# A graph network's edge loop: stores of the count matrix issued by GpSimd instead of ScalarE, and the next tile's differences placed among them

## What was changed

The seven stores of a tile's counts are no longer issued by ScalarE but by GpSimd, in order, each after the waits for its batches that it had before. In GpSimd's program for tile b the sums of tile b - 2 come first, then four stores of tile b - 1, then the differences for tile b + 1, then the last three stores. Before, the differences of tile b came at the head of tile b; now only those of tile 0 do.

```diff
             with pool.If(fast == 1):
+                def differences(b, par):
+                    pool.wait_ge(dst_in[par], 8 * CPT * (b - par) + 16 * CPT)
+                    late(pool, dst_ready, 2 * b - 2)
+                    for h in range(2):
+                        pool.tensor_tensor(rel[:, par, h, :, :], dst_w[:, par, h, :, :],
+                                           base[:, bass.ds(b * CPT, CPT)].unsqueeze(2).to_broadcast([P, CPT, CK]),
+                                           ALU.subtract).then_inc(rel_ready, 1)
+
+                def store_rows(st, at, store):
+
+                    last = min(2 * store + 1, NBATCH - 1)
+                    cols = slice(store * 8 * P, (tiles_of(last)[-1] + 1) * P)
+                    wait_copied(pool, st, 2 * store)
+                    if last != 2 * store:
+                        wait_copied(pool, st, last)
+                    pool.dma_start(count_rows[at, cols], rowsT[:, store % 4, 0:cols.stop - cols.start]
+                                   ).then_inc(rows_out[store % 4], 16)
+
                 def tile(b, par, windows, turns, node, attend):
-                    if windows:
-                        pool.wait_ge(dst_in[par], 8 * CPT * (b - par) + 16 * CPT)
-                        late(pool, dst_ready, 2 * b - 2)
-                        for h in range(2):
-                            pool.tensor_tensor(rel[:, par, h, :, :], dst_w[:, par, h, :, :],
-                                               base[:, bass.ds(b * CPT, CPT)].unsqueeze(2).to_broadcast([P, CPT, CK]),
-                                               ALU.subtract).then_inc(rel_ready, 1)
+                    if isinstance(b, int) and b == 0:
+                        differences(b, par)
+                    if turns:
+                        at = rows_of(pool, b - 1)
                     if node:
                         ...
                         pool.tensor_tensor(aggr[:, :], aggr[:, :], sums[:, 3, :], ALU.add).then_inc(aggr_s, 1)
+                    if turns:
+                        for store in range(4):
+                            store_rows(b - 1, at, store)
+                    if windows and not (isinstance(b, int) and b == NT - 1):
+                        differences(b + 1, 1 - par)
+                    if turns:
+                        for store in range(4, NSTORE):
+                            store_rows(b - 1, at, store)
@@ scalar, rows(st, par, batch) @@
                         act.activation(rowsT[:, buf, half:half + len(tiles) * P], tp[:, (par + batch) % 2, 0:len(tiles) * P],
                                        ACT.Copy).then_inc(tp_used, 1)
-                    if batch % 2 == 1 or batch == NBATCH - 1:
-                        cols = slice(store * 8 * P, (4 * batch + len(tiles)) * P)
-                        wait_copied(act, st, 2 * store)
-                        if batch % 2 == 1:
-                            wait_copied(act, st, batch)
-                        act.dma_start(count_rows[bass.ds(st * P, P), cols], rowsT[:, buf, 0:cols.stop - cols.start]
-                                      ).then_inc(rows_out[buf], 16)
```

## The program it belongs to

```python
def _L0_gnn_ref(h, edge_attr, src, dst, W1, b1, W2, b2, eps):
    m = h[src] + edge_attr
    aggr = jax.ops.segment_sum(m, dst, num_segments=N_NODES)
    hidden = jax.nn.relu(aggr @ W1 + b1)
    mlp_out = hidden @ W2 + b2
    return (1.0 + eps[0]) * h + mlp_out

def _L1_gnn_ref(embeds, qW, kW, vW, rows, cols):
    q = (embeds[rows] @ qW).reshape(e, HEADS, dh)
    k = (embeds[cols] @ kW).reshape(e, HEADS, dh)
    v = (embeds[cols] @ vW).reshape(e, HEADS, dh)
    scores = jnp.clip(jnp.einsum('ehd,ehd->eh', q, k), -10.0, 10.0)
    exp_s = jnp.exp(scores)
    norms = jax.ops.segment_sum(exp_s, rows, num_segments=nvar)[rows]
    w = exp_s / (norms + 1e-08)
    res = jax.ops.segment_sum(w[:, :, None] * v, rows, num_segments=nvar).reshape(nvar, d)
    return embeds + res

h = jnp.maximum(_layernorm(x, axis=-1), 0.0)
x = x + _L0_gnn_ref(h, edge_attr_96, src, dst, ...)
h = jnp.maximum(_layernorm(x, axis=-1), 0.0)
x = x + _L1_gnn_ref(h, L1_gnn_qW, L1_gnn_kW, L1_gnn_vW, src, dst)
```

## Where the time went without the edit

| | |
|---|---|
| time, median of 3 runs | 3056.19 us (3055.84 to 3062.16) |
| the profiled execution's own time, its span | 3059.69 us, 3057.9 us |
| busy: TensorE, VectorE, ScalarE, GpSimd (whole span) | 73%, 89%, 74%, 52% |
| edge loop, 700 to 1030 us (330 us): TensorE busy | 289.94 us |
| same stretch: VectorE, ScalarE, GpSimd busy | 274.12, 221.11, 37.55 us |
| same stretch: DMA share, rate, granted clock | 0.80, 276 GB/s, 1.00 |
| stores of 512 KB, issued by ScalarE: number, us from issue to landing | 294, 3.1 |
| loads of destinations, issued by SyncE: number, us to landing | 196, 3.4 |

### Its profile

One profiled execution on the slowest core, in us unless ns is written; L12 is line 12 of the kernel. 1 busy time (PEld: TensorE's weight loads), 2 busy tenths in 40 slices (PEclk: granted clock), 3 DMA queues, 4 the chain that ended last, 5 costly groups with the idle time before them and its releaser, 6 DMA issues. The chain is left out here.

```text
span 3057.9 us, 73312 instructions
## 1 busy us (share of the span) xinstructions
PE 2223.5 (73%) x23141; PEld 1055.9 (35%) x23141; DVE 2729.4 (89%) x3788; ACT 2266.5 (74%) x3445; POOL 1598.4 (52%) x941
## 2 busy tenths in 40 slices
PE   4398888888888866667666666666666666666666
PEld 3277777777777731111111111111111111111111
DVE  5788888888888859999999999999999999999998
ACT  0266666666666658888888887888888878888887
POOL 1511111111111127777777777777777777777776
PEclk9799999999999979999999999999999999999999
DMA  5588777878878733332333333333333333333332
GB/s 157 140 294 277 275 274 274 276 275 281 281 277 277 261 122 88 85 91 82 90 83 90 85 88 85 88 89 86 88 85 90 87 85 88 87 88 87 84 87 56
DMA packets 318177, 449.81 MB, mean 147 GB/s; under 512 B 118228, under 2 KB 279580, under 8 KB 317942
## 3 DMA queue, kind: packets, MB, share of 16 engines
q1 hardware_dynamic: 258239, 282.06, 31.9%
q10 hardware_dynamic: 58903, 163.27, 14.7%
q0 software_dynamic: 800, 1.64, 0.2%
HBM read 268.78 MB, written 178.07 MB: 146 GB/s over the span
## 5 line engine op out<-in xcount | busy, mean ns | idle before, releaser
L1306 POOL TENSOR_TENSOR wa<-wa,counts 128x968 f32<-128x968 f32 (+1 forms) x637 | 1424.2, 2236 | 503.4 <-ACT wa L1286 503.4
L1220 PE MATMUL sca<-qb,kb 32*128 32x484 f32 (+1 forms) x2548 | 698.1, 624 | 615.8 <-DVE wa L1354 597.8
L1323 DVE SCALAR_TENSOR_TENSOR wb<-scb,counts 128x968 f32<-128x968 f32 (+1 forms) x637 | 741.4, 1164 | 56.9 <-issue 7.3
L1354 DVE TENSOR_SCALAR wa<-sca 128x968 f32<-128x968 f32 (+1 forms) x637 | 734.5, 1153 | 0.0
L1282 ACT ACTIVATE scb<-scb 128x968 f32<-128x968 f32 (+1 forms) x637 | 611.1, 959 | 156.0 <-DVE scb L1349 156.0
L1220 PE MATMUL scb<-qb,kb 32*128 32x484 f32 (+1 forms) x2548 | 698.1, 624 | 0.0
L1286 ACT ACTIVATE wa<-wa 128x968 f32<-128x968 f32 (+1 forms) x637 | 642.0, 1008 | 26.5
L1233 PE MATMUL acc<-wb,vb 128*32 128x484 f32 (+1 forms) x2548 | 647.6, 587 | 2.5 <-POOL wa L1306 2.5
L1233 PE MATMUL acc<-wa,vb 128*32 128x484 f32 (+1 forms) x2548 | 647.6, 587 | 0.0
L1220 PEld LDWEIGHTS sca<-qb,kb 32*128 32x128 f32 x2548 | 193.6, 185 | 1164.0 <-DVE wa L1354 1130.2
L962 ACT ACTIVATE slab<-grp 128x392 f16<-128x392 f32 x784 | 384.0, 497 | 266.8 <-PE grp L1068 225.3
(11 more groups left out here) (159 smaller groups left out, 2013.9 us busy)
## 6 DMA issues: line engine op xcount, KB each, us to landing
count_d<-rowsT ACTq DMA_DIRECT2D x294, 512.0 KB, 3.1
counts<-count_d SPq DMA_DIRECT2D x588, 242.0 KB, 2.6
attr_w<-in_edge_attr SPq DMA_DIRECT2D x392, 240.0 KB, 3.7
counts<-count_d SPq DMA_DIRECT2D x49, 232.0 KB, 2.6
keys_d<-srct SPq DMA_DIRECT2D x1, 6875.0 KB
dst_w<-dstf_d SPq DMA_DIRECT2D x196, 5.0 KB, 3.4
count_d<-rowsT ACTq DMA_DIRECT2D x49, 64.0 KB, 3.3
q_d<-qt SPq DMA_DIRECT2D x49, 64.0 KB, 2.6
```

The lines of the kernel that those rows point to most:

```text
L1220: last = pe.matmul(bank, kb[32 * q:32 * q + 32, t * P:(t + 1) * P], qb[32 * q:32 * q + 32, par, 0:wd], start=True, stop=True)
L1306: pool.tensor_tensor(wa[:, r, :, 0:wd], wa[:, r, :, 0:wd], cnt[:, t % C, 0:wd].unsqueeze(1).to_broadcast([P, 2, wd]), ALU.mult).then_inc(w ...
L1323: dve.scalar_tensor_tensor(out=wb[:, ring(t), :, 0:wd], in0=scb[:, (par + t) % 2, :, 0:wd], scalar=REST_LO, in1=cnt[:, t % C, 0:wd].unsque ...
L1354: dve.tensor_scalar(wa[:, r, :, 0:wd], sca[:, :, 0:wd], CLIP, -CLIP, ALU.min, ALU.max).then_inc(clip_a, 1)
```

## Measured

Change in run time: +1.5%.

| | before | after |
|---|---|---|
| time, median of 4 runs | 3056.02 us | 3103.53 us |
| ratio, 95% interval | | 1.0146 (1.0124 to 1.0169) |
| span of the profiled execution | 3057.9 us | 3096.0 us |
| first one-hot product of the edge loop, first product of the attention | 129.6, 1111.0 us | 128.6, 1152.2 us |
| first to last product of the attention | 1930.4 us | 1927.2 us |

The kernel became slower by 47 us (medians). In the two profiled executions, 38 us apart, the stretch from the first one-hot product to the first product of the attention grew by 42 us (981.4 to 1023.6 us), and the attention took 3 us less: the loss lies in the edge loop.

What follows compares the result with a forecast made beforehand. The prediction took TensorE, with least slack among TensorE, ScalarE and VectorE, to bound the edge loop. From the 49 x 0.94 = 46 us bound it counted half: 3056 - 23 = 3033 us, range 2990 to 3105 us.

Steps and rivals of the forecast that it cites:

- delay a slab copy: Edge loop, tile end: ScalarE's close stores start the slab copy 0.99 us late; TensorE stands for it, 0.94 us a tile.
- the upper bound: Edge loop: most the change could gain, by the slab wait alone, 49 x 0.94 = 46 us.
- half of a bound: Edge loop: 23 us counted as gain, the rest eaten by some slowing of VectorE and of the transfers.
- should still be in time: GpSimd's differences for the next tile, moved between two stores: destinations they wait for should arrive in time; no size given.
- the four row buffers should absorb: Edge loop stores: landing comes later with GpSimd issuing, and the four row buffers should absorb it; no size given.
- 1.5 to 2 us of GpSimd for one store: GpSimd's store issue, often held while VectorE compares: 10 to 14 us of a 19.7 us tile, which GpSimd can carry.
- The strongest contrary case: GpSimd's issues held 2.5 us or more each; copies wait, differences late, 1 to 2 us a tile, about 3130 us; slower 0.32.

## Looking back

### Why the prediction was wrong

The prediction was 3033 us, faster; measured were 3103.53 us, slower by 47 us (1.5%).

**What was right.** It said that ScalarE's issues at the end of a tile delay a slab copy for which TensorE stands, about 0.94 us a tile, and that taking them away frees it. The undisturbed tiles of the changed kernel take 18.3 us against 19.4 us, 1.1 us less, a little more than the 0.94 us that was called the upper bound. With the destinations loaded earlier the whole kernel took 3030.15 us. That this is near the 3033 us forecast confirms nothing, as the forecast was half of a bound and the half was a guess. Of the seven issues only the last three count: with the first four alone moved to GpSimd, it took 3057.32 us, the time of before.

**The step that failed.** It said of the destinations behind which the differences stay that they "should still be in time", and put no number on it. The trace of the kernel before had one: differences at 701.52 us, wanted by VectorE at 703.56 us, 2.0 us to spare. The load is issued only when TensorE has used earlier attributes. In the changed kernel it came 1.6 us later in VectorE's tile in every second tile, so that its result was wanted sooner after the issue (5.6 us instead of 7.2 us in the tile looked at), and it took longer (7.75 us instead of 5.2 us to the differences). That the slack was overdrawn is the main cause of the outcome: VectorE stood 37.4 us for the differences in 15 of 32 tiles, and issuing the destination loads about 6 us earlier took the kernel from 3103.53 to 3030.15 us and left no such wait, while the same edit in the kernel before gave 3055.65 us, no change. The edit also made half of the attribute loads leave 6 us later; that this has no part in the gain was not tested by itself, but no engine waits for attributes in the rows of any of these traces.

**A second step that failed.** It said that "the four row buffers should absorb" later landings. From 400 to 1050 us the copies into them waited 26.3 us for stores in the changed kernel and 42.0 us with the destinations loaded earlier, against nothing before.

**Why a wait of 2.4 us cost 4.4 us.** VectorE's stand of 2.4 us emptied TensorE for 2.7 us, and 1.7 us after it had resumed the granted clock fell from 2.4 to 1.2 GHz for most of 3.8 us, worth 1.7 us of work. That this follows from the stand is read from the traces; no run changed the clock alone. The changed kernel had 19 stands of over 2 us and 17 falls from 200 to 1080 us, the kernel before none of either; with the destinations loaded earlier one stand, of 3.5 us for a copy of ScalarE, and one fall behind it. The sum counts tiles: 19 long ones at +3.1 us and 23 short ones at -1.1 us make 34 us, of the 42 us by which the edge loop of the profiled execution grew. Most of the rest lies ahead of them: VectorE wrote its first keys at 198.5 us instead of 193.4 us.

**Why the loads took longer** was shown in part. With four stores issued by GpSimd at the old pace, destinations landed after 3.8 us instead of 3.4 us; with seven and the new pace after 4.3 us. In the long tile looked at, the four loads landed 4.9 to 5.4 us after their issue, against 3.0 to 3.5 us before, and SyncE took 2.5 us to issue them, against 2.0 us. Full DMA engines are no explanation by themselves: their share was 0.94 and 1.12 from 684 to 688 us, and 1.09 and 1.03 at the same place before (698 to 702 us). What differs is who issues the stores and where they stand: 0.4 us ahead of the first load and 2.3 us behind it in the long tile, 2.9 us ahead and 0.8 us behind before. Which of the two makes the difference was not tested. The Trainium skill, "DMA: Bandwidth & Descriptors", section "Issuing engines are not separate DMA queues", says that transfers interleave on the same 16 engines whoever issues them, and that other issuers save only the issuing time. By that rule the change could bring ScalarE's issue time and nothing for the transfers, and the traces agree that nothing more was gained: the stores did not land sooner but later, the first four of a tile 3.9 us after issue instead of 3.1 us at the old pace.

**A price that was mis-sized.** The prediction took 1.5 to 2 us of GpSimd for one store, because an indirect transfer beside a VectorE instruction with two inputs had taken 5.59 us. (That one ended 0.8 us after VectorE's instruction, 89.27 against 88.45 us, not half a microsecond.) The stores took 0.54 us, at most 0.60 us, beside the same kind of instructions, and GpSimd was never short of time. The strongest contrary case, late differences because GpSimd is overloaded, 3130 us, named the right symptom and the wrong source. The Trainium skill, "SBUF — State Buffer", section "Who interferes with whom", says that a VectorE instruction with two SBUF inputs contends with GpSimd instructions that read SBUF and not with those that only write it. By it stores would not be held if their issue only writes SBUF, and none was; the indirect transfer takes its indices from SBUF, which would put it among the readers. No run here tests either of these.

**In-order engines.** GpSimd's last three stores stood behind its wait for destinations, left in a burst and, in the tile looked at, landed after 4.2 to 8.4 us, so that row buffers came late. With the differences on VectorE the kernel took 3055.28 us and the waits for row buffers fell from 26.3 to 9.0 us, while VectorE still stood 14.8 us for destinations. How much of these 48 us is the burst and how much the shorter way from load to VectorE stays open; no run kept the differences on GpSimd and put them behind the last store.

### What to carry to other kernels

A gain in a loop shortens the time between every issue and its use: before counting it, list the transfers that just arrive in time, with their slack in us, and compare it with the gain and with what the change adds to the transfer. Here 2.0 us of slack in a load of 5 KB decided over 73 us. A wait for a load between two stores on an in-order engine holds the stores behind it, so look there too. Of several issues taken off a busy engine only those count behind which someone waits.

### What the runs showed of the hardware that was not expected

- A store from SBUF to DRAM, of 128 rows of 4 KB in six cases of seven, occupied GpSimd for 531 to 604 ns in all 343 cases, those beside VectorE's two-input comparisons included; the same store took ScalarE 338 ns in the median and 865 ns at most. At equal pace the first four stores of a tile landed 3.9 us after GpSimd's issue, and 3.1 us after ScalarE's.
- A single stand of TensorE of 2.68 us in a loop that otherwise kept it 88% busy was followed by a fall to 1.2 GHz that came 1.7 us after the work had resumed. 17 of 19 tiles with such a stand show a fall.
- The loop did not settle at a middle pace but mostly alternated between 18.3 and about 22.5 us. Two long tiles in a row (25.0 and 21.8 us) and later two short ones in a row (18.3 and 18.5 us) shifted the order on the way, so the pattern is not fixed by the loop's body of two tiles.
